# Weight operands of a Strassen-style gated block: made once and kept in DRAM, instead of made for each pair of token tiles

## The chip, the cores and the metric

The kernel runs on one core of a Trainium2 chip. The metric is the device time of one execution in microseconds (us), the median of several runs. Its engines work from instruction queues of their own and meet through semaphores: TensorE (PE, matmuls; PEld is its weight load), VectorE (DVE), ScalarE (ACT), GpSimd (POOL), and SyncE (SP), which here issues every DMA, in the order of its program.

## The reference

```python
xn = layernorm(x)                         # x: 2048 tokens x 512
q = k = elu(heads(xn @ Wqk + bqk))        # 16 heads of 32
v, u = silu(xn @ Wv + bv), silu(xn @ Wu + bu)
kv  = einsum('bhnd,bhne->bhde', k, v)     # over all tokens
out = layernorm(q @ kv) * ln_g + ln_b
s   = (u * out) @ Wo + bo
g   = silu((silu(xn @ w_gate.T) * (xn @ w_up.T)) @ w_down.T)   # 2048 hidden
return x + s * g
```

All is float32.

## The kernel before, in words

**Precision.** A float32 product is made of three matmuls in a rounded format: each operand is split into a high part (a rounding copy by ScalarE, `*_hi`) and a low part (the difference, by GpSimd for weights, `*_lo`), and hi·hi, hi·lo and lo·hi are added up in PSUM.

**Tiling.** The tokens come in four tiles of 512, worked on as two pairs (`p` = 0, 1). Within a pair each projection is done for 256 output features at once, as a *group*, by a 2 x 2 scheme with seven products (`run_group`, from line 1231): the weights' four quarter blocks and three needed sums of them give seven operands (A11, A12, A22, S1 to S4), the tokens' quarter blocks give seven more. A group is 7 products x 2 blocks x 3 matmuls = 42 matmuls. A pair has 20 groups: K0, K0+1 (keys), U0, U0+1, then eight couples gate(p, c), up(p, c). The values (V) are projected plainly at the start of a pair (`project_v`): 8 blocks of 128 tokens x 4 `k` x 3 matmuls. After the groups of couple c come the matmuls of `project_down` (48) for the couple before.

**Weights.** For each group SP loads 512 KB (`load_raw`, L298), GpSimd makes the sums (`weight_sums`, L430 to L435), ScalarE the four high parts (`weight_his`, L541 to L555), GpSimd the four low parts (`weight_los`, L444; each counts `w_split`). The operands lie in a ring of two slots, `wop_hi` and `wop_lo`; ScalarE may write a slot once TensorE has finished the products of the group two before (`prod_done`). The down projection's weights are split in the same way (`down_his` L574, `down_los` L461, counted by `d_split`), the values' weights by `wv_his` (L567) and `wv_los` (L455). All of this is done in both pairs, on the same weights.

**Between the pairs.** The order of every engine is written out by hand. In the last couple of pair 0 TensorE runs gate(0, 7), `project_down(6)`, up(0, 7), and then goes to `project_v(2, 0)` of pair 1, whose four `k` steps each wait for one part of the values' weights. GpSimd runs `weights(up(0, 7))`, `token_sums(1)` (L468, L470), `wv_los(1)`, `down_los(7)`. VectorE has the low parts of the next tokens (`x_op_los`, L857) between its additions for up(0, 7).

**SP's queue** in a couple c: load gate(p, c+1), load up(p, c+1), load the down weights of c+1; between them, transfers that swap activations out to DRAM and back. Its last loads ahead of the output stage are `w_o` (L382) and `y_dram[0]` (L384). ScalarE takes `w_o` in `wo_his` (L729), and its next instruction but the down weights' split is `snapshot(up(1, 7))` (L635), which TensorE's fifth product of that group waits for (`p1_done`).

Of the kernel before, what the change touches and what calls it, by code (L numbers as in the profile page):

```python
# [12 lines left out]
P = 128  # L13
# [19 lines left out]
def build(nc, x, xT, w_in, w_down, w_v, w_o, bqk, bu, bo, ln_g, ln_b, bv, outT):  # L33
# [13 lines left out]
    with ctx:  # L47
# [12 lines left out]
        g_dram = scratch("g_dram", (2, P, NK, TILE))  # L60

# [46 lines left out]
        wo_loaded = sem("wo_loaded")  # L108
        q_stored = [sem(f"q_stored{j}") for j in range(2)]
# [109 lines left out]
        def wv_of(tensor, p, k, columns=slice(0, TILE)):  # L219
# [4 lines left out]
        V_PIECES = [[(0, slice(0, TILE)), (1, slice(0, TILE)), (2, slice(0, TILE)), (3, own), (3, spill)]  # L224
                    for own, spill in ((slice(0, OP), slice(OP, TILE)), (slice(OP, TILE), slice(0, OP)))]
# [7 lines left out]
        def raw_v(p, k):  # L233
            return raw_slot(v_ring(p) + k // 2)[:, k % 2, :]
# [44 lines left out]
        def _(sp):  # L279
# [5 lines left out]
            def load_wv(p):  # L285
                r = v_ring(p)
                for n in range(2):
                    if p == 1:
                        sp.wait_ge(w_split, parts(r - 2 + n, 4))
                    sp.dma_start(raw_slot(r + n), w_v[:, 2 * n:2 * n + 2, :]).then_inc(w_loaded[(r + n) % 2], 16)  # L290

            def load_raw(gamma):
                if gamma > LAST:
                    return
                r = ring(gamma)

                sp.wait_ge(w_split, parts(r, 0) if gamma % NG == 0 else parts(r - 2, 4))
                sp.dma_start(raw_of(gamma), w_in[gamma % NG]).then_inc(w_loaded[r % 2], 16)  # L298

            def load_down(C):  # L300
                if C >= 1 and C < 2 * NCP:
                    sp.wait_ge(d_split, 2 * C)
                if C < 2 * NCP:
                    sp.dma_start(raw_down[:, :, :], w_down[C % NCP]).then_inc(d_loaded, 16)
# [17 lines left out]
            load_wv(0)  # L322
# [8 lines left out]

            for p in range(2):
                load_raw(group(p, U0))
# [5 lines left out]
                load_raw(group(p, U0 + 1))  # L339
                load_raw(gate(p, 0))  # L340
                store_q(p)
                load_raw(up(p, 0))
                store_u(p, 0)
                store_u(p, 1)
                for c in range(NCP):
                    if c < NCP - 1:
                        load_raw(gate(p, c + 1))
                        load_raw(up(p, c + 1))
# [22 lines left out]
                    if p == 1 and c % 2 == 0 and 2 <= c <= 6:  # L371
# [46 lines left out]
        def _(pool):  # L418
# [28 lines left out]
            def weights(gamma):  # L447
                if gamma <= LAST:
                    weight_sums(gamma)
                    weight_los(gamma)  # L450

            def wv_los(p):
                for n, (k, part) in enumerate(V_PIECES[p]):
                    pool.wait_ge(w_hi, parts(v_ring(p), n + 1))
                    pool.tensor_tensor(wv_of(wop_lo, p, k, part), raw_v(p, k)[:, part], f32(wv_of(wop_hi, p, k, part)),  # L455
                                       ALU.subtract).then_inc(w_split, 1)
# [22 lines left out]
            wv_los(0)  # L479
# [4 lines left out]
            for p in range(2):  # L484
                if p == 0:
                    token_sums(0)
                else:
                    weight_sums(group(1, K0))
                    weight_los(group(1, K0), range(0, 3))
                weight_los(group(p, K0), range(3, 4))  # L490
                for j in range(1, GATE0 + 2):
                    weights(group(p, j))
                down_los(NCP * p)
                weights(gate(p, 1))
                for c in range(1, NCP):
                    weights(up(p, c))
                    if c < NCP - 1:
                        weights(gate(p, c + 1))
                    elif p == 0:
                        token_sums(1)  # L500
                        wv_los(1)
                    down_los(NCP * p + c)
                    if p == 0 and c in (3, 5):
                        power(2 + c // 4)
                    if p == 1 and c % 2 == 1:
                        power(NT + c // 2)
# [12 lines left out]
        def _(act):  # L519
            def weight_his(gamma, which=range(4)):  # L520

                if gamma > LAST:
# [3 lines left out]
                p, j = gamma // NG, gamma % NG  # L526

                def free(n):
                    if j in (K0, K0 + 1):
                        act.wait_ge(v_ready, 2 * NB * (p + 1))  # L530
                    else:
                        act.wait_ge(prod_done, prods(gamma - 2, n))

                if 0 in which:
                    act.wait_ge(w_loaded[r % 2], 16 * raw_loads(r))
                    if j == K0:
                        if p == 1:
                            act.wait_ge(prod_done, prods(gamma - 1))
                    else:
                        free(5)  # L540
# [5 lines left out]
                if 2 in which:  # L546
                    if j > K0 + 1:
                        free(N_PROD)
# [3 lines left out]
                if 3 in which:  # L552
                    if j == K0:
# [3 lines left out]
            def wv_his(p, which=range(5)):  # L557
                r = v_ring(p)
                for n in which:
                    k, part = V_PIECES[p][n]  # L560
                    if n in (0, 2):
                        act.wait_ge(w_loaded[(r + k // 2) % 2], 16 * (1 if p == 0 else raw_loads(r - 2 + k // 2) + 1))
                    if p == 1 and n == 0:
                        act.wait_ge(prod_done, prods(gate(0, NCP - 1)))
                    if p == 1 and n == len(V_PIECES[p]) - 1:
                        act.wait_ge(prod_done, prods(up(0, NCP - 1), 6))
                    act.activation(wv_of(wop_hi, p, k, part), raw_v(p, k)[:, part], ACT.Copy).then_inc(w_hi, 1)  # L567

            def down_his(C):
                act.wait_ge(d_loaded, 16 * (C + 1))  # L570
                if C >= 1:
                    act.wait_ge(f_ready, 8 * C)
                for u in range(2):
# [46 lines left out]
            wv_his(0)  # L620
# [120 lines left out]
            for p in range(2):  # L741
# [31 lines left out]
                for c in range(1, NCP):  # L773
# [22 lines left out]
                    if p == 0 and c == NCP - 1:  # L796
                        x_op_his(range(1, 2))
                        wv_his(1, range(0, 4))
                        x_op_his(range(2, 3))
                        wv_his(1, range(4, 5))  # L800
                        x_op_his(range(3, 4))
# [361 lines left out]
        def _(pe):  # L1163
# [23 lines left out]
            def project_v(i, b):  # L1187
# [10 lines left out]
                for k in range(NK):  # L1198
                    if j == 0 and b == 0:
                        pe.wait_ge(w_split, parts(v_ring(p), k + 1 + k // 3))  # L1200
# [14 lines left out]
            def one_product(gamma, n, psum, op, xo, first):  # L1215

                pe.wait_ge(w_split, parts(ring(gamma), (1, 2, 3, 2, 1, 4, 3)[n]))
# [56 lines left out]
            def project_down(C):  # L1274

                c = C % NCP
                for n in range(8):
                    t, m = n // NK, n % NK
                    pe.wait_ge(h_split, 4 * C + 3 + t)
                    pe.wait_ge(d_split, 2 * C + 2)  # L1280
# [146 lines left out]
```

## Time and profile before

| | us |
|---|---|
| median of 3 runs (713.16 to 713.74) | 713.29 |
| the profiled execution, its time | 713.04 |
| the profiled execution, its span (first to last instruction) | 711.1 |

| engine | busy us | share of the span |
|---|---|---|
| PE | 697.0 | 98% |
| PEld | 580.8 | 82% |
| DVE | 450.3 | 63% |
| POOL | 402.7 | 57% |
| ACT | 319.3 | 45% |

The 16 DMA engines moved 73.54 MB, 103 GB/s over the span, at 29.2% of their time. The mean granted clock of TensorE is 0.995 of full speed. Matmuls overlap: one of 512 columns is shown with 0.39 us, and the next begins 0.23 us after it. Whether TensorE lost time is seen from gaps between starts and from the time an instruction stood waiting, not from the busy share.

### The profile page before, as it was taken

How to read it: one execution, taken by the hardware profiler on the slowest of the kernel's cores; microseconds unless marked ns; L12 is line 12 of the kernel's file. 1: busy time of each engine (PE TensorE's matmuls, PEld its weight loads, DVE VectorE, ACT ScalarE, POOL GpSimd, SP SyncE). 2: the span in 40 equal slices, each digit the busy share in tenths (PEclk: the TensorE clock that was granted, in tenths of full speed). 3: DMA queues.
4: the chain of work that ended last, by engine and by line, in shares of the span. 5: the costliest groups of instructions: out<-in, count | busy, mean ns of one | idle time of the engine just before them, and what ended most of it. 6: DMA issues, size and time to landing. Idle time of an engine off the chain costs nothing.

```text
span 711.1 us, 10186 instructions
## 1 busy us (share of the span) xinstructions
PE 697.0 (98%) x3722; PEld 580.8 (82%) x3722; DVE 450.3 (63%) x692; ACT 319.3 (45%) x560; POOL 402.7 (57%) x397
## 2 busy tenths in 40 slices
PE   6999999999999999998999999999999999999997
PEld 6887888888888888876888888888888888888786
DVE  6587346646665583678654375756586566758864
ACT  4769654343263445435388543344153414523340
POOL 4659797375654655537458777455754646423341
PEclk8999999999999999999999999999999999999999
DMA  6203531411201010203146350107102510433682
GB/s 206 76 30 127 191 122 37 177 32 64 85 31 59 30 60 31 81 10 103 30 148 231 108 196 30 60 31 265 60 31 65 202 60 30 147 119 114 251 297 109
DMA packets 21904, 73.54 MB, mean 103 GB/s; under 512 B 2784, under 2 KB 2784, under 8 KB 18912
## 3 DMA queue, kind: packets, MB, share of 16 engines
q1 hardware_dynamic: 21856, 72.89, 29.2%
q8 instruction: 31, 0.51, 0.3%
q14 instruction: 17, 0.14, 0.1%
HBM read 55.06 MB, written 17.83 MB: 103 GB/s over the span
## 4 chain that ended last, share of the span: by engine, by line
PE 90%; DVE 5%; POOL 2%; issue 1%; ACT 1%; DMA 1%; SPq 0%; POOLq 0%; DVEq 0%; ACTq 0%
PE bank L1166 28%; PE bank L1168 28%; PE bank L1167 28%; PE bank L1308 2%; POOL wop_lo L455 1%; PE bank L1258 1%; PE bank L1184 1%; PE bank L1317 1%; PE bank L1270 1%; DVE f L883 1%; DMA f<-in_x 1%; DVE xb_lo L1076 1%; DVE xb_lo L851 1%; PE bank L1173 1%; DVE xt_lo L872 1%
## 5 line engine op out<-in xcount | busy, mean ns | idle before, releaser
L444 POOL TENSOR_TENSOR wop_lo<-raw,wop_hi 128x512 fp32r<-128x512 f32 x80 | 82.9, 1036 | 136.7 <-ACT wop_hi L541 132.2
L1166 PE MATMUL bank<-xt_hi,wop_hi 128*128 128x512 f32 x352 | 137.1, 389 | 1.1 <-DVE u L918 1.1
L1167 PE MATMUL bank<-xt_lo,wop_hi 128*128 128x512 f32 x352 | 136.9, 389 | 0.0
L1168 PE MATMUL bank<-xt_hi,wop_lo 128*128 128x512 f32 x352 | 136.9, 389 | 0.0
L1053 DVE TENSOR_TENSOR f<-f,bank 128x512 f32<-128x512 f32 x112 | 77.0, 688 | 72.1 <-PE bank L1168 72.1
L1166 PE MATMUL bank<-xb_hi,wop_hi 128*128 128x512 f32 x272 | 107.5, 395 | 1.9 <-DVE hb L935 1.4
L1168 PE MATMUL bank<-xb_hi,wop_lo 128*128 128x512 f32 x272 | 105.9, 389 | 0.0
L1167 PE MATMUL bank<-xb_lo,wop_hi 128*128 128x512 f32 x272 | 105.9, 389 | 0.0
L444 POOL TENSOR_TENSOR wop_lo<-wsum,wop_hi 128x512 fp32r<-128x512 f32 x80 | 101.8, 1294 | 0.0
L1168 PE MATMUL bank<-h_hi,wd_lo 128*128 128x512 f32 x256 | 99.6, 389 | 0.0
L1166 PE MATMUL bank<-h_hi,wd_hi 128*128 128x512 f32 x256 | 99.6, 389 | 0.0
L1167 PE MATMUL bank<-h_lo,wd_hi 128*128 128x512 f32 x256 | 99.6, 389 | 0.0
L705 ACT ACTIVATE h_hi<-hb 128x512 fp32r<-128x512 f32 x64 | 38.9, 632 | 119.4 <-DVE hb L994 119.4
L461 POOL TENSOR_TENSOR wd_lo<-raw_down,wd_hi 128x512 fp32r<-128x512 f32 x32 | 41.4, 1316 | 73.1 <-ACT wd_hi L574 73.1
L1166 PEld LDWEIGHTS bank<-xt_hi,wop_hi 128*128 128x128 f32 x352 | 66.1, 188 | 15.3 <-DVE u L918 1.6
L1168 PEld LDWEIGHTS bank<-xt_hi,wop_lo 128*128 128x128 f32 x352 | 66.1, 188 | 13.8
L1167 PEld LDWEIGHTS bank<-xt_lo,wop_hi 128*128 128x128 f32 x352 | 66.1, 188 | 13.7
L935 DVE TENSOR_TENSOR g<-bank,u 128x512 f32<-128x512 f32 x54 | 37.3, 691 | 44.3 <-PE bank L1168 44.2
L1166 PEld LDWEIGHTS bank<-xb_hi,wop_hi 128*128 128x128 f32 x272 | 51.1, 188 | 13.0 <-DVE hb L935 1.9
L1168 PEld LDWEIGHTS bank<-xb_hi,wop_lo 128*128 128x128 f32 x272 | 51.1, 188 | 10.8
L1167 PEld LDWEIGHTS bank<-xb_lo,wop_hi 128*128 128x128 f32 x272 | 51.1, 188 | 10.0
L1168 PEld LDWEIGHTS bank<-h_hi,wd_lo 128*128 128x128 f32 x256 | 48.0, 188 | 10.0
(118 smaller groups left out, 1157.1 us busy)
## 6 DMA issues: line engine op xcount, KB each, us to landing
raw<-in_w_in SPq DMA_DIRECT2D x40, 512.0 KB, 3.7
raw_down<-in_w_down SPq DMA_DIRECT2D x16, 512.0 KB, 3.4
q_dram<-rb SPq DMA_DIRECT2D x4, 1024.0 KB, 4.9
ra<-q_dram SPq DMA_DIRECT2D x4, 1024.0 KB, 7.2
ra<-u_dram SPq DMA_DIRECT2D x4, 1024.0 KB, 4.8
y_dram<-ra SPq DMA_DIRECT2D x3, 1024.0 KB, 9.2
f<-in_x SPq DMA_DIRECT2D x8, 256.0 KB, 6.0
raw<-in_w_v SPq DMA_DIRECT2D x4, 512.0 KB, 6.0
```

The source lines that it names most:

```text
L444: pool.tensor_tensor(wop(wop_lo, gamma, op, ops), src, f32(wop(wop_hi, gamma, op, ops)), ALU.subtract)\
L455: pool.tensor_tensor(wv_of(wop_lo, p, k, part), raw_v(p, k)[:, part], f32(wv_of(wop_hi, p, k, part)), ALU.subtract).then_inc(w_split, 1)
L461: pool.tensor_tensor(wd_lo[:, u, :], raw_down[:, u, :], f32(wd_hi[:, u, :]), ALU.subtract)\
L705: act.activation(h_hi[:, i, :], hb[:, i, :], ACT.Copy).then_inc(h_rounded, 1)
L851: dve.tensor_tensor(xb_lo[i][:, :, tokens], half_of(ra, i)[:, :, tokens], f32(xb_hi[i][:, :, tokens]), ALU.subtract).then_inc(x_split, 1)
L872: dve.tensor_tensor(two(xt_lo, op), two(rb, op), f32(two(xt_hi, op)), ALU.subtract).then_inc(t_split, 1)
L935: return dve.tensor_tensor(dst, bank[psum][:, :], u[:, :], ALU.add)
L1053: dve.tensor_tensor(f[:, n, :], f[:, n, :], source, ALU.add).then_inc(f_added, 1)
L1166: pe.matmul(out, w[0], a[0], start=first, stop=False, skip_group_check=onto)
L1167: pe.matmul(out, w[0], a[1], start=False, stop=False, skip_group_check=onto)
L1168: return pe.matmul(out, w[1], a[0], start=False, stop=last, skip_group_check=onto)
L1308: last = pe.matmul(bank[4 + b][:, m * P:(m + 1) * P], half_of(ra, 0)[:, m, b * P:(b + 1) * P], kvblk[:, m, :], start=True, stop=True)
```

## The change

In pair 0 the operands are made as before, and SP then stores them: per group eight DMAs (four parts, high and low; three parts of 256 KB, one of 128 KB), per couple two of 512 KB for the down weights, and once two of 1 MB for the values' weights. In pair 1 nothing is summed or split: SP loads the same parts straight into the ring, each after the product that frees it, and TensorE waits for the loads. The work of ScalarE and GpSimd on weights goes in pair 1, and `load_raw`, `load_down` and `load_wv` with it. New waits: ScalarE waits for the store of the group two before ahead of writing its slot, and for the store of the down weights ahead of writing theirs.

```diff
+        def store_wv():
+            sp.wait_ge(w_split, parts(0, 5))
+            for lo, tensor in enumerate((wop_hi, wop_lo)):
+                sp.dma_start(wv_dram[lo]..., f32(tensor[:, 0:NK * TILE])).then_inc(wv_stored, 16)
+        def load_wv_parts(ks):
+            sp.wait_ge(wv_stored, 32)
+            for k in ks:
+                sp.wait_ge(prod_done, prods(gate(0, NCP - 1)) if k < NK - 1 else prods(up(0, NCP - 1), 6))
+                if k in (0, NK - 1):
+                    sp.wait_ge(ops_stored[k // (NK - 1)], 16 * 8 * (NG // 2))
+                for lo, tensor in enumerate((wop_hi, wop_lo)):
+                    sp.dma_start(f32(wv_of(tensor, 1, k)), wv_dram[lo][:, k, :]).then_inc(wv_loaded[k], 16)
+        def store_ops(gamma):
+            for n in range(4):
+                sp.wait_ge(w_split, parts(ring(gamma), n + 1))
+                for lo, tensor in enumerate((wop_hi, wop_lo)):
+                    sp.dma_start(part_in_dram(gamma, lo, n), f32(part_of(tensor, gamma, n)))...
+        def load_ops(gamma, which=(1, 0, 3, 2)):
+            ...
+            for n in which:
+                if j == K0 + 1 or j == K0 and n == 3:
+                    sp.wait_ge(v_ready, 2 * NB * 2)
+                else:
+                    sp.wait_ge(prod_done, prods(gamma - (1 if j == K0 else 2), (5, 4, 7, 6)[n]))
+            ...
+        def store_wd(c):
+            sp.wait_ge(d_split, 2 * (c + 1))
+            ...
+        def load_wd(c):
+            sp.wait_ge(f_ready, 8 * (NCP + c))
+            sp.wait_ge(wd_stored, 32 * NCP)
+            ...
+        def next_weights(gamma):
+            if gamma // NG == 0:
+                load_raw(gamma)
+                store_ops(gamma - 2)
+            else:
+                load_ops(gamma)
...
                     elif p == 0:
-                        load_wv(1)
-                        load_raw(group(1, K0))
+                        store_ops(gate(0, c))
+                        store_ops(up(0, c))
+                        store_wd(c)
+                        load_wv_parts(range(0, NK - 1))
+                        load_ops(group(1, K0), (1, 0))
                         sp.wait_ge(c22_done, up(0, c) + 1)
                         load_bv()
-                        load_raw(group(1, K0 + 1))
-                    load_down(NCP * p + c + 1)
+                        load_wv_parts(range(NK - 1, NK))
+                        load_ops(group(1, K0), (2, 3))
+                        load_ops(group(1, K0 + 1))
+                        load_wd(0)
+                    if p == 1 and c >= 1:
+                        load_wd(c)
...
-            sp.wait_ge(w_split, parts(ring(LAST), 4))
+            sp.wait_ge(w_split, parts(ring(up(0, NCP - 1)), 4))
             sp.dma_start(raw[:, :, :], w_o).then_inc(wo_loaded, 16)
... (ScalarE)
                 def free(n):
                     ...
                         act.wait_ge(prod_done, prods(gamma - 2, n))
+                        act.wait_ge(ops_stored[gamma % 2], 16 * 8 * (gamma // 2))
... (GpSimd: after token_sums(1))
-                        wv_los(1)
... (TensorE, project_v)
+                    if i == 2 and b == 0:
+                        pe.wait_ge(wv_loaded[k], 32)
... (TensorE, one_product)
+                    pe.wait_ge(ops_loaded[gamma % 2][part - 1], 32 * (gamma % NG // 2 + 1))
```

## Rows read from the trace of the kernel before

**Rows 1.** The page, part 1: busy us, share, instructions of each engine.
```profile
PE 697.0 (98%) x3722; PEld 580.8 (82%) x3722; DVE 450.3 (63%) x692; ACT 319.3 (45%) x560; POOL 402.7 (57%) x397
```
**Rows 2.** Waits of PE over the span: us in total, times, longest.
```profile
PE bank L1166 <- DVE hb L935: 1.4, 1, 1.4
PE bank L1166 <- POOL wop_lo L455: 1.2, 1, 1.2
```
**Rows 3.** Busy time by window: us, busy of PE to POOL, clock, DMA share, GB/s.
```profile
345.00:640.00 295.00, 295.00 (x1652) 247.76 (x1651) 184.54 (x294) 131.60 (x235) 170.89 (x175) 1.00 0.31 109
```
**Rows 4.** PE's timeline at the pair boundary: start, us, instruction, idle before.
```profile
319.09 0.39 PE L1168 MATMUL bank<-xt_hi,wop_lo 128*128 128x512 f32 x1
320.91 0.50 PE L1166 MATMUL bank<-xb_hi,wop_hi 128*128 128x512 f32 x1 [1.43 <-DVE hb L935]
...
326.04 0.50 PE L1166 MATMUL bank<-wop_hi,xb_hi 128*128 128x512 f32 x1 [1.18 <-POOL wop_lo L455]
```
**Rows 5.** POOL's timeline there.
```profile
314.52 2.42 POOL L470 TENSOR_TENSOR rb<-ra,rb 128x1024 f32<-128x1024 f32 x1 [12.41 <-DVE rb L866]
```
**Rows 6.** The chain that ended last, there: start, us, what.
```profile
316.94 3.05 POOL wop_lo L455 x2
```
**Rows 7.** DVE's timeline there.
```profile
316.11 4.14 DVE L857 TENSOR_TENSOR xb_lo<-ra,xb_hi 128x1024 fp32r<-128x1024 f32 x2
```
**Rows 8.** SP's timeline in pair 0: eight loads of 256 KB.
```profile
132.08 4.29 SPq L282 DMA_DIRECT2D rb<-in_x  x8
```
**Rows 9.** Windows around stores of 1 MB and 512 KB and those loads.
```profile
69.00:73.00 4.00, 4.00 (x21) 3.28 (x20) 1.37 (x3) 3.94 (x6) 4.00 (x4) 1.00 1.03 426
75.50:79.00 3.50, 3.50 (x17) 2.92 (x16) 0.84 (x2) 3.18 (x7) 2.48 (x4) 1.00 0.94 365
134.00:141.00 7.00, 7.00 (x32) 5.82 (x31) 6.19 (x10) 2.42 (x5) 0.53 (x1) 1.00 0.93 329
```
**Rows 10.** PE's timeline at the start.
```profile
10.02 0.66 PE L1184 MATMUL bank<-ident,f 128*128 128x128 f32 x4 [2.00 <-DVE f L883]
...
14.26 1.12 PE L1184 MATMUL bank<-ident,f 128*128 128x128 f32 x4 [0.30 <-DVE f L883]
```
**Rows 11.** Windows there, where the granted clock fell and rose.
```profile
12.00:12.50 0.50, 0.09 (x1) 0.00 (x0) 0.50 (x1) 0.50 (x2) 0.50 (x2) 0.55 1.09 357
...
18.50:19.00 0.50, 0.50 (x5) 0.50 (x4) 0.47 (x3) 0.00 (x0) 0.00 (x0) 0.62 1.13 410
```
**Rows 12.** SP's timeline ahead of the output stage.
```profile
624.85 0.33 SPq L382 DMA_DIRECT2D raw<-in_w_o  x1
```
**Rows 13.** ACT's timeline there.
```profile
630.07 1.67 ACT L729 ACTIVATE wop_hi<-raw 128x512 fp32r<-128x512 f32 x3 [3.15 <-DMA raw<-in_w_o]
636.50 1.15 ACT L574 ACTIVATE wd_hi<-raw_down 128x512 fp32r<-128x512 f32 x2 [4.76 <-PE bank L1168]
641.39 0.60 ACT L635 ACTIVATE p<-bank 128x512 f32<-128x512 f32 x1 [3.74 <-PE bank L1168]
```
**Rows 14.** The chain there: the first matmul of up(1, 7)'s fifth product.
```profile
645.43 0.23 PE bank L1166
```
**Rows 15.** ACT's timeline in pair 0: high parts of U0 and of gate(0, 1).
```profile
58.48 0.61 ACT L541 ACTIVATE wop_hi<-raw 128x512 fp32r<-128x512 f32 x1
...
98.21 0.62 ACT L541 ACTIVATE wop_hi<-raw 128x512 fp32r<-128x512 f32 x1
```
**Rows 16.** POOL's timeline: the last low parts of K0, U0 and gate(0, 0).
```profile
45.87 0.74 POOL L444 TENSOR_TENSOR wop_lo<-raw,wop_hi 128x256 fp32r<-128x256 f32 x1 [4.46 <-ACT wop_hi L555]
...
63.32 1.18 POOL L444 TENSOR_TENSOR wop_lo<-raw,wop_hi 128x256 fp32r<-128x256 f32 x1
...
81.17 0.75 POOL L444 TENSOR_TENSOR wop_lo<-raw,wop_hi 128x256 fp32r<-128x256 f32 x1
```
**Rows 17.** SP's timeline in pair 1: the last u store.
```profile
398.29 1.84 SPq L315 DMA_DIRECT2D u_dram<-g  x2
```
**Rows 18.** DVE's timeline: the write that this store must precede.
```profile
405.53 0.69 DVE L935 TENSOR_TENSOR g<-bank,u 128x512 f32<-128x512 f32 x1 [0.70 <-PE bank L1168]
```

More of the change, by code:

```diff
@@ L108, in build @@
         wo_loaded = sem("wo_loaded")
+        ops_stored = [sem(f"ops_stored{j}") for j in range(2)]
+        wv_stored = sem("wv_stored")
+        wd_stored = sem("wd_stored")
+        ops_loaded = [[sem(f"ops_loaded{j}_{n}") for n in range(4)] for j in range(2)]
+        wv_loaded = [sem(f"wv_loaded{k}") for k in range(NK)]
+        wd_loaded = sem("wd_loaded")
         q_stored = [sem(f"q_stored{j}") for j in range(2)]
@@ L295, in load_raw, with load_down @@
+            def load_raw(gamma):
                 r = ring(gamma)
-                sp.wait_ge(w_split, parts(r, 0) if gamma % NG == 0 else parts(r - 2, 4))
+                sp.wait_ge(w_split, parts(r, 0) if gamma == 0 else parts(r - 2, 4))
                 sp.dma_start(raw_of(gamma), w_in[gamma % NG]).then_inc(w_loaded[r % 2], 16)
[L300 to L304, printed above, removed]
+            def load_down(c):
+                if c >= 1:
+                    sp.wait_ge(d_split, 2 * c)
+                sp.dma_start(raw_down[:, :, :], w_down[c]).then_inc(d_loaded, 16)
@@ L447, in weights, with wv_los @@
             def weights(gamma):
[L448 to L455, printed above, removed]
+                weight_sums(gamma)
+                weight_los(gamma)
+            def wv_los():
+                for n, (k, part) in enumerate(V_PIECES):
+                    pool.wait_ge(w_hi, parts(0, n + 1))
+                    pool.tensor_tensor(wv_of(wop_lo, 0, k, part), raw_v(k)[:, part], f32(wv_of(wop_hi, 0, k, part)),
                                        ALU.subtract).then_inc(w_split, 1)
@@ L478, in _ @@
             power(0)
-            wv_los(0)
+            wv_los()
             power(1)
@@ L482, in _ @@
             weight_los(group(0, K0), range(0, 3))
-            for p in range(2):
-                if p == 0:
-                    token_sums(0)
-                else:
[L488 to L500, printed above, removed]
-                        wv_los(1)
[L502 to L506, printed above, removed]
+            token_sums(0)
+            weight_los(group(0, K0), range(3, 4))
+            for j in range(1, GATE0 + 2):
+                weights(group(0, j))
+            down_los(0)
+            weights(gate(0, 1))
+            for c in range(1, NCP):
+                weights(up(0, c))
+                if c < NCP - 1:
+                    weights(gate(0, c + 1))
+                else:
+                    token_sums(1)
+                down_los(c)
+                if c in (3, 5):
+                    power(2 + c // 4)
+            for s in range(NT):
+                power(NT + s)
             for k in range(NK):
@@ L552, in weight_his, with wv_his @@
                 if 3 in which:
-                    if j == K0:
+                    if gamma == K0:
                         free(N_PROD)
                     act.activation(wop(wop_hi, gamma, A22, 1), c1[:, OP:2 * OP], ACT.Copy).then_inc(w_hi, 1)
-            def wv_his(p, which=range(5)):
-                r = v_ring(p)
+            def wv_his(which=range(5)):
                 for n in which:
-                    k, part = V_PIECES[p][n]
+                    k, part = V_PIECES[n]
                     if n in (0, 2):
[L562 to L567, printed above, removed]
+                        act.wait_ge(w_loaded[k // 2], 16)
+                    act.activation(wv_of(wop_hi, 0, k, part), raw_v(k)[:, part], ACT.Copy).then_inc(w_hi, 1)
             def down_his(C):
+                if C >= NCP:
+                    return
                 act.wait_ge(d_loaded, 16 * (C + 1))
```

97 lines of the change are left out of this document (61 added, 36 removed).

## The prediction, made before the changed kernel was run

> **What bounds the kernel now.** I read the page's busy shares first. TensorE is busy for 697.0 of 711.1 us [rows 1]. Then PE's own waits over the span: outside the start the two longest are 1.4 and 1.2 [rows 2]. From 345 to 640 us, nearly all of pair 1, PE is busy in every microsecond, while ACT has 131.6 us of work in 295 and POOL 170.9 [rows 3]. So the work that the change takes from ACT and POOL in pair 1 hides under TensorE already. What can be won is only what TensorE waits for, and of that the change touches the pair boundary: PE's starts there step from 319.09 to 320.91 and stop again until 326.04 [rows 4]. From 319.09 to 326.04 there are 16 steps; at 0.23 us each (the chain's piece, [rows 14]) they need 3.7 us and took 6.95, so the boundary loses about 3.3 us. That is the most that can be gained; the question is what the new queue does.
>
> **Removed in pair 1.** 20 groups of sums and splits, 8 down splits, one V split: worth nothing, the cover is TensorE's unbroken work [rows 3]. The boundary's wait for `wv_los` (1.2 us [rows 2]) goes too, but the loads take its place.
>
> **Step 1, the boundary.** SP works in order. Ahead of `load_wv_parts` stands `store_wd(7)`, which waits for `d_split` of the last down weights. GpSimd makes these after `token_sums(1)`, whose last operation runs from 314.52 to 316.94 [rows 5]. In the kernel before, the two operations of the same size that followed took 3.05 us [rows 6], slowed by VectorE's L857 pair, which took 4.14 us beside them [rows 7]; the two of `down_los(7)` now meet the same pair. So `d_split` is full at 320.0. (So the 1.4 us wait for VectorE's sum, behind that pair, stays as well.) TensorE is ready for V's first block at 322.3 (320.91 and six steps [rows 4]).
>
> From 320.0 SP issues, in this order: 2 stores of wd (1.05 MB), k = 0, 1, 2 (6 loads, 1.57 MB), K0's parts 1 and 0 (4 loads, 1.05 MB), bv (0.26 MB), and then k = 3 (2 loads, 0.52 MB). Block 0 of V needs all four k. Issuing costs 4.29/8 = 0.54 us each for loads of this size [rows 8]: 15 take about 8 us. Bytes cost more. Rates: 426 GB/s for long rows, 365 for stores of 512 KB, 329 for loads of 256 KB, the three windows in this order [rows 9]. The fixed part: w_o's 1.05 MB was issued at 624.85 and used at 630.07 [rows 12, 13], 5.2 us, less 1.05/0.42 = 2.5 leaves 2.7 us. So k = 3 lands at 320.0 + 2.7 + 1.05/0.42 + 3.41/0.329 = 320.0 + 2.7 + 2.5 + 10.4 = 335.6. TensorE used k = 3 at 326.04 [rows 4], so the step costs 9.5 us. Bounds: if only issue counts, 320.0 + 8 + 2.7 = 330.7, 4.7 us; at 0.30 MB/us instead of 0.329 it is 336.6, 10.6 us. I take 9.5, as the byte rate is the nearest row. The floor of the step is above zero: even at 0.43 us an issue (5.6 us for 13, two less if wd is left out) plus 2.7 k = 3 lands at 328.3.
>
> **Step 2, the clock.** At the start PE had 2.0 us of idle before 10.02 and short bursts after it [rows 10], and the granted clock fell to half (2.4 to 1.2 GHz) at about 12.1 [rows 11]. It rose at about 18.8, after work without a break from 14.26 [rows 10, 11]. At the boundary TensorE would be idle from 322.3, do three bursts of 0.7 us as k = 0, 1, 2 land (about 327 to 332), and be idle again until 335.6. That is longer than the idle at the start, so I let it restart at half clock and stay for the same 4.6 us; half of that is lost, 2.3 us. Bounds: nothing, to 3.4 us (half of the whole low stretch). The Trainium skill says this too (TensorE: Matmul & The Clock Gate, "HAM oscillation — how this bites in real kernels"): a wait for a DMA between bursts sends the next burst back to half rate. By that rule the total is as below; with a clock that holds it would be 2.3 us less. The trace agrees, for the start.
>
> **Step 3, the output stage.** w_o was issued at 624.85, when the last group's split was done [rows 12]. Now SP first passes `load_wd(7)`, which waits for `project_down(14)`, done at 636.45 (ACT's split waited for the same, 636.50 [rows 13]). Then 2 loads of 512 KB and w_o, 2.1 MB: 636.5 + 2.7 + 2.1/0.42 = 644.2. ScalarE takes w_o before `snapshot(up(1, 7))`: its three copies (1.67 us [rows 13]) end at 645.9, the snapshot (0.60) at 646.5 instead of 642.0 [rows 13]. TensorE's fifth product of the group began at 645.43 [rows 14] and needs it: 1.2 us later. Bounds 0.5 to 2.5 (0.33 to 0.43 MB/us, and y_dram[0] queued behind 2.1 MB more). VectorE's later chain shifts with it.
>
> **Step 4, pair 0's stores.** They add 1 + 8 issues a group (about 4.5 us of SP) and 1.83 MB, 5.1 us at 365 GB/s, in groups of 9.5 to 20 us of TensorE. The tightest places: K0's parts are split at 46.6 [rows 16]; raw U0 and eight stores, 2.36 MB, land at 46.6 + 2.7 + 6.5 = 55.8; ACT writes that slot at 58.48 [rows 15], 2.7 us to spare. gate(0, 0) is split at 81.9 [rows 16], but its stores queue up: from 64.5, when U0 is split [rows 16], three raw loads, q, u and the stores of U0, U0+1 and gate(0, 0) are 11.3 MB, landed at 64.5 + 2.7 + 11.3/0.365 = 98.2, against ACT's 98.21 [rows 15]: no wait or a slight one on ACT, which has some 2 us before TensorE's fifth product of up(0, 0) would feel it. Cost 0, bounds 0 to 3.
>
> **Step 5, pair 1's loads.** Each part is asked for when the group two before frees it, one group (9.5 us) or one group and `project_down` (20 us) ahead of its use; 1.83 MB take 5.6 us plus 2.7. The narrowest place is another: u's last store, issued at 398.29 [rows 17], now follows up(1, 0)'s loads and the first u store, and it lands at (398.3 - 1.5, the end of U0+1) + 2.7 + 2.6/0.42 = 405.7 against VectorE's write at 405.53 [rows 18]; that write is wanted by TensorE's last product 1.9 us later. Cost 0, bounds 0 to 2. The bytes of a couple, 4.7 to 7.9 MB in 30 us, are within 10 MB.
>
> **Sum.** 9.5 + 2.3 + 1.2 = +13.0 us on the profiled 713.04: 726.0. The median of the runs was 0.25 above that execution: 726.3.
>
> **Rivals.**
> A, the other side: the V loads do arrive in time, and the boundary's waits go. The point of decision is `d_split`: full before about 311, so that SP's fifteen issues and 12.9 us of bytes end by 325, it would free 3.3 us: 710.0. For it: VectorE's and GpSimd's slowdown of each other goes with `wv_los`. Against: GpSimd comes to those weights only at 316.94, behind `token_sums(1)` [rows 5]. 3%.
> B, the boundary is mild: issue rate rules and the clock holds, +4.7 + 1.2: 719.2. For it: rates up to 426 GB/s [rows 9]. Against: those are for long rows. 12%.
> C, the queue also fills elsewhere: steps 4 and 5 at their upper bounds, +3 +2 on the sum, 731.3. For it: margins of nothing at 98.2 and 405.7. Against: the slack behind each of them. 12%.
> D, small transfers don't overlap. The Trainium skill (DMA: Bandwidth & Descriptors, "Bandwidth", Measured) asks for DMAs of 1 MiB or more and has the fixed 2 us paid by each. Worked from rows as a mechanism here: each 256 KB would take 2.7 + 0.8 = 3.5 us by itself, eight stores 28 us against at most 20 us a group, and pair 0 alone would grow by about 14 us in each of 18 groups (they have 14 on average now), to some 960. Against it: eight such loads were issued in 4.29 us [rows 8] and moved at 329 GB/s [rows 9]. By that rule, the trace disagrees. 1%.
> E, what is hidden stays hidden, all of it: no change, 713.3. It needs the same early `d_split` and an early w_o. 2%.
>
> **Chances.** The forecast 70%, with its own range 722 to 730; A 3, B 12, C 12, D 1, E 2. The range 719 to 731.5 leaves out A, D, E and parts of B and C. Within 0.2% (1.4 us) is what a measurement can't tell from no change: faster 3%, same 2%, slower 95%.
>
> **What would show it.** PE's waits should have a new first entry at V's first block, on a DMA into wop, 8 to 12 us in all, with the clock at half in the window behind it. SP's stores of wd should be issued at about 320, k = 3's loads some 7 us later, landing at 335 or so. ACT's snapshot of up(1, 7) should follow `wo_his` at once. ACT and POOL should lose some 60 and 130 us of work, TensorE's 345 to 640 stretch should be as full as before. Wrong it would be if wd's stores were issued well before 320, if the loads landed before 329, or if PE showed new waits inside pair 0.

## The result, and the profile after

The changed kernel takes 729.1 us (median of 4 runs, 728.19 to 731.5) against 713.5 for the kernel before beside it: ratio 1.0224, 95% interval 1.0198 to 1.0249, slower by 15.6 us. A second comparison gave 730.4 against 712.2, 1.0254 (1.0226 to 1.0283). The profiled execution took 728.85 us, 15.8 more than that of before; its span is 727.1. The forecast was 726.3 in a range of 719 to 731.5.

The page of the changed kernel: busy times, and the DMA queue.

```profile
PE 701.8 (97%) x3722; PEld 581.9 (80%) x3722; DVE 445.3 (61%) x692; ACT 269.7 (37%) x459; POOL 223.1 (31%) x216
...
DMA packets 69713, 152.21 MB, mean 209 GB/s; under 512 B 8096, under 2 KB 18336, under 8 KB 66464
...
q1 hardware_dynamic: 69664, 151.56, 59.4%
```

Against [rows 1] ACT lost 50 us of work and POOL 180 (the prediction had some 60 and 130). DMA bytes doubled. None of the saved work is seen in the time; what TensorE waited for is. PE's waits over the span:

```profile
PE bank L1237 <- DMA wop_lo<-wv_dram: 10.5, 3, 6.6
...
PE bank L1237 <- ACT p L710: 1.7, 1, 1.7
...
PE bank L1237 <- DVE hb L1006: 1.4, 1, 1.4
...
PE bank L1347 <- issue: 0.3, 1, 0.3
```

The 1.2 us on `wv_los` of [rows 2] are gone; three waits for DMAs took their place. PE's timeline at the pair boundary, for [rows 4] (first: the last of up(0, 7)'s products; then the starts of V's k = 0, 2 and 3; then the first matmul at full rate):

```profile
319.49 0.50 PE L1237 MATMUL bank<-xb_hi,wop_hi 128*128 128x512 f32 x1 [1.43 <-DVE hb L1006]
...
327.71 0.77 PE L1237 MATMUL bank<-wop_hi,xb_hi 128*128 128x512 f32 x1 [6.56 <-DMA wop_lo<-wv_dram]
...
331.57 0.80 PE L1237 MATMUL bank<-wop_hi,xb_hi 128*128 128x512 f32 x1 [0.92 <-DMA wop_lo<-wv_dram]
...
336.25 0.80 PE L1237 MATMUL bank<-wop_hi,xb_hi 128*128 128x512 f32 x1 [3.02 <-DMA wop_lo<-wv_dram]
...
340.25 0.49 PE L1237 MATMUL bank<-wop_hi,xb_hi 128*128 128x512 f32 x1
```

SP's timeline there (start, us, what it issued): nothing before `d_split`, then wd, V's k = 0 (k = 1, 2 and K0's parts stand between), bv and k = 3.

```profile
319.99 0.32 SPq L351 DMA_DIRECT2D wd_dram<-wd_hi  x1
320.35 0.43 SPq L351 DMA_DIRECT2D wd_dram<-wd_lo  x1
320.90 0.72 SPq L322 DMA_DIRECT2D wop_hi<-wv_dram  x1
...
327.82 0.60 SPq L383 DMA_DIRECT2D u<-in_bv  x1
328.53 0.44 SPq L322 DMA_DIRECT2D wop_hi<-wv_dram  x1
329.01 0.46 SPq L322 DMA_DIRECT2D wop_lo<-wv_dram  x1
```

Windows (columns as in [rows 3]: the window, its length, busy time of PE, PEld, DVE, ACT and POOL, granted clock, DMA share, GB/s): some 17 us at half clock at the boundary (two of its windows are shown), then most of pair 1. There PE is as full as in [rows 3] but for 1.8 us, the stall of 0.3 us and the wait for the snapshot of up(1, 7), although POOL has 5 us of work left.

```profile
324.00:332.00 8.00, 3.37 (x7) 2.10 (x8) 1.78 (x3) 5.97 (x8) 0.00 (x0) 0.50 0.94 302
...
334.00:340.00 6.00, 3.75 (x9) 2.99 (x10) 1.29 (x2) 0.63 (x1) 0.00 (x0) 0.50 0.29 107
340.00:342.00 2.00, 2.00 (x10) 1.62 (x9) 0.07 (x1) 0.00 (x0) 0.00 (x0) 0.89 0.00 0
360.00:660.00 300.00, 298.16 (x1663) 249.57 (x1661) 181.89 (x300) 84.23 (x139) 5.35 (x6) 1.00 0.60 212
```

**Where the time went.** Both kernels run the same 2832 matmuls of products and V in the same order, so the start of the n-th in one can be taken from the n-th in the other. This offset (after less before, us) is flat except in a few places, and its steps add up to the whole difference. The last column is a second profile of the same changed kernel (experiment 10).

| place | step | in the second profile |
|---|---|---|
| start, up to U0+1 | -1.4 | +0.8 |
| rest of pair 0, with all its stores | 0.0 | 0.0 |
| boundary, to V's k = 3 | +11.6 | +11.7 |
| the same block at half clock | +1.9 | +1.5 |
| first accumulation of kv in pair 1 | +0.6 | 0.0 |
| gate(1, 0), last product, behind additions that wait for the u store | +0.3 | +2.3 |
| from there to up(1, 7) (the stretch of [rows 3]) | 0.0 | 0.0 |
| up(1, 7)'s fifth product | +1.8 | +1.4 |
| the rest, to the end | +1.1 | +0.1 |
| sum | 16.0 | 17.8 |

The boundary and the wait at up(1, 7) repeat within 0.4 us; the start and the places around the accumulation differ from run to run. (kv is accumulated twice in each pair, once for each token tile: ahead of gate(p, 0) and ahead of up(p, 0).)

### The profile page after: what moved, and what is told of

The parts are those of the page before. It is cut to its first block, busy times and chain, and to the rows that moved or that the text cites. A ratio compares the mean times of both kernels' runs of the same rounds, so it can differ in the third digit from the quotient of the medians.

```text
span 727.1 us, 10188 instructions
## 1 busy us (share of the span) xinstructions
PE 701.8 (97%) x3722; PEld 581.9 (80%) x3722; DVE 445.3 (61%) x692; ACT 269.7 (37%) x459; POOL 223.1 (31%) x216
## 4 chain that ended last, share of the span: by engine, by line
PE 86%; DVE 5%; ACT 3%; POOL 2%; DMA 2%; SPq 1%; issue 1%; DVEq 0%; POOLq 0%; ACTq 0%
PE bank L1237 27%; PE bank L1238 27%; PE bank L1239 27%; PE bank L1388 2%; PE bank L1335 1%; DMA wop_lo<-wv_dram 1%; PE bank L1397 1%; PE bank L1347 1%; DVE xb_lo L922 1%; DVE xb_lo L1147 1%; POOL wd_lo L546 1%; DVE f L954 1%; SPq L322 1%; DMA f<-in_x 1%; DVE stats L885 1%
## 5 line engine op out<-in xcount | busy, mean ns | idle before, releaser
L507 POOL TENSOR_TENSOR rstd<-veps,half 128x4 f32<-128x4 f32 x8 | 8.5, 1063 | 343.7 <-DVE veps L899 343.7
L1238 PEld LDWEIGHTS bank<-xt_lo,wop_hi 128*128 128x128 f32 x352 | 66.1, 188 | 13.6
L530 POOL TENSOR_TENSOR wop_lo<-raw,wop_hi 128x512 fp32r<-128x512 f32 (+1 forms) x40 | 41.3, 1032 | 60.4 <-ACT wop_hi L618 56.0
L1237 PEld LDWEIGHTS bank<-h_hi,wd_hi 128*128 128x128 f32 x256 | 48.0, 188 | 10.0
```

The lines of the kernel that those rows point to most:

```text
L507: pool.tensor_tensor(rstd[:, :], veps[:, :], half[:, :], ALU.pow).then_inc(ln_rstd, 1)
L530: pool.tensor_tensor(wop(wop_lo, gamma, op, ops), src, f32(wop(wop_hi, gamma, op, ops)), ALU.subtract)\
L1237: pe.matmul(out, w[0], a[0], start=first, stop=False, skip_group_check=onto)
L1238: pe.matmul(out, w[0], a[1], start=False, stop=False, skip_group_check=onto)
```

## The experiments

Each is told as an edit of the changed kernel, unless it says otherwise. The kernel before beside them took 713.5 (1 to 4), 712.6 (5 to 8), 712.2 (9 and 10) and 712.4 us (11 and 12).

**1. wd's stores behind V's loads.** SP no longer waits for `d_split` ahead of the loads.

```diff
-                        store_wd(c)
                         load_wv_parts(range(0, NK - 1))
                         load_ops(group(1, K0), (1, 0))
                         sp.wait_ge(c22_done, up(0, c) + 1)
                         load_bv()
                         load_wv_parts(range(NK - 1, NK))
+                        store_wd(c)
```

> Only change against the changed kernel: store_wd(7) stands behind the loads of the values' weights (k = 0 to 3) instead of ahead of them. Theory (SP's queue is held at the split of the last down weights, full at 320.0): k = 0, 1, 2 are issued near 300 and landed before TensorE comes to V at 321; bv and k = 3 are issued from 319.5 to 321 and land near 325, so at most one wait of about 2 us is left at V and the clock stays at full: 729.1 - 11.6 - 1.9 + 0.4 = about 716. Rival (the burst of bytes of many small loads at the boundary is what takes the time, whatever stands ahead of it): waits of 5 us and more at V stay, 721 or more.

Measured: 718.7 us (717.89 to 719.64), ratio 1.0076 (1.0054 to 1.0099). One line moved takes 10.4 of the 15.6 us away. SP issued k = 0 to 2 at 302.4 to 304.8 and TensorE did not wait for them. It did wait for k = 3: its loads stand behind bv's, which waits for TensorE's last product (`c22_done`). PE's timeline, then the window behind it:

```profile
328.51 0.50 PE L1237 MATMUL bank<-wop_hi,xb_hi 128*128 128x512 f32 x1 [2.35 <-DMA wop_lo<-wv_dram]
```

```profile
329.00:332.00 3.00, 3.00 (x9) 2.36 (x8) 1.29 (x2) 3.00 (x5) 0.00 (x0) 0.50 0.55 215
```

The expectation that the clock would hold was wrong: after 2.35 us of waiting it was at half for about three us. Between matmuls 1271 and 1292 the offset steps by 2.75 us, of which some 1.6 is the clock. So the 13.6 us of the boundary (-1.4 to 12.2) are `store_wd(7)` at the head of the queue for the greater part. The rest comes of what still stands ahead of k = 3, K0's parts and bv's wait; experiment 7 moves both, and the wait goes.

**2. k = 3's loads right behind k = 0 to 2.** wd's stores stay in front.

```diff
                         load_wv_parts(range(0, NK - 1))
+                        load_wv_parts(range(NK - 1, NK))
                         load_ops(group(1, K0), (1, 0))
                         sp.wait_ge(c22_done, up(0, c) + 1)
                         load_bv()
-                        load_wv_parts(range(NK - 1, NK))
```

> Only change: k = 3 of the values' weights is loaded straight behind k = 0, 1, 2, ahead of K0's two parts and bv; store_wd(7) stays ahead of all of them. Theory (the bytes queued ahead of k = 3 set its landing, 0.33 MB/us): 1.31 MB less ahead of it, 4.0 us earlier, 725.1. Rival 1 (the issue on SP sets it): 5 issues less, 2.7 us, 726.4. Rival 2 (landing is set by something else, as the read back of stored data): no change, 729.

Measured: 726.25 us (724.84 to 727.1), 1.018 (1.0156 to 1.0204). The waits are now two, none at k = 3:

```profile
PE bank L1237 <- DMA wop_lo<-wv_dram: 7.5, 2, 6.3
```

The boundary costs 9.8 us (0.57 to 10.32) instead of 13.6: 3.8 less for four loads and bv, 1.3 MB, taken from in front of k = 3, which is 1.3/0.329 = 4.0 at the byte rate of [rows 9] and 5 x 0.54 = 2.7 at the issue rate of [rows 8]. The offset lies with the first and the median (2.8 less) with the second, so this run doesn't tell the two rates apart. The 6.3 us before k = 0 are left: the wait for `d_split` and the first loads' own time.

**3. w_o ahead of the last down weights.**

```diff
+                    if p == 1 and c == NCP - 1:
+                        sp.wait_ge(w_split, parts(ring(up(0, NCP - 1)), 4))
+                        sp.dma_start(raw[:, :, :], w_o).then_inc(wo_loaded, 16)
                     if p == 1 and c >= 1:
                         load_wd(c)
```

> Only change: w_o is loaded in the last couple of pair 1 ahead of load_wd(7) instead of behind it. Theory (ScalarE's snapshot of up(1, 7) stands behind the copies of w_o): PE's wait of 1.7 us for the snapshot goes, and what follows it in the output stage, 0.4 us: 727.0. Rival (y_dram[0], 1 MB behind the down weights' loads, is what the output stage waits for): under 0.5 us, 728.7.

Measured: 726.87 us (726.4 to 727.11), 1.0189 (1.0164 to 1.0215), 2.2 less. In the changed kernel ACT's timeline has (wo_his, then the snapshot)

```profile
657.99 1.67 ACT L804 ACTIVATE wop_hi<-raw 128x512 fp32r<-128x512 f32 x3 [17.99 <-DMA raw<-in_w_o]
659.56 0.58 ACT L710 ACTIVATE p<-bank 128x512 f32<-128x512 f32 x1
```

with w_o issued at 650.35, behind `load_wd(7)` at 649.51; in this one

```profile
644.35 1.68 ACT L805 ACTIVATE wop_hi<-raw 128x512 fp32r<-128x512 f32 x3 [3.16 <-DMA raw<-in_w_o]
655.66 0.60 ACT L711 ACTIVATE p<-bank 128x512 f32<-128x512 f32 x1 [9.64 <-PE bank L1240]
```

The snapshot waits for TensorE again instead of for a load, and the offset has no step at up(1, 7). Step 3's chain is confirmed.

**4. TensorE kept at work while it waits.** Products of the identity, whose result nobody reads, ahead of V's k steps.

```diff
                     if i == 2 and b == 0:
+                        if k == 0:
+                            pe.wait_ge(f_added, 8 * (NCP - 1))
+                        keep_warm((40, 0, 12, 22)[k])
                         pe.wait_ge(wv_loaded[k], 32)
```

> Only change: while TensorE waits for k = 0, 2 and 3 of the values' weights it multiplies the identity by itself 40, 12 and 22 times (into a PSUM bank that is free), so that it is not idle. Theory (the clock fell to half in the wait and cost 2.0 us of matmuls from 336.25 to 340.25): the clock stays at 1.0, the loads land as before, 727.1. Rival (the low clock costs nothing, since other waits take it up): 729.

Measured: 731.67 us (730.64 to 731.76), 1.0255. The clock held, but 40 and 22 products are longer than the waits and delayed V themselves. The next run has fewer.

**5. The same with 28, 0, 10, 16.**

> As the run before it, with 28, 10 and 16 products of the identity (0.23 us each, as that run's trace shows: 9.20 us for the first 40), so that they end before the parts land, after 6.4, 2.3 and 3.7 us. Theory (the low clock after the wait costs 2 us): granted clock 1.0 through V, 727.2. Rival (it costs nothing of itself): 729.

Measured: 730.49 us (729.43 to 732.22), 1.0248. Boundary 12.6 us (1.21 to 13.78), still with k = 3 held up by the products, and 3.9 us lost at the accumulation of kv. The 727.2 expected didn't come, and the run doesn't say what the clock is worth; experiments 9 and 10 compare it side by side.

**6. The u stores ahead of up(1, 0)'s loads.** For step 5, the place that the prediction called the narrowest.

```diff
+                if p == 1:
+                    store_u(p, 0)
+                    store_u(p, 1)
                 next_weights(up(p, 0))
-                store_u(p, 0)
-                store_u(p, 1)
+                if p == 0:
+                    store_u(p, 0)
+                    store_u(p, 1)
```

> Only change against the changed kernel: in pair 1 the two u stores are issued ahead of up(1, 0)'s loads instead of behind them. Theory (the last u store lands behind 1.8 MB of loads and 1 MB of the first u store, and VectorE's write into g waits for it): VectorE's wait of 2.5 us and TensorE's steps of 1.0 us in gate(1, 0) go, up(1, 0)'s loads start some 3 us later and are still in time: 728.1. Rival: the loads for up(1, 0) are late instead, a new DMA wait of TensorE at up(1, 0), 730 or more.

Measured: 729.81 us (727.96 to 731.24), 1.0242: no difference in the medians. In the changed kernel's two profiles the write of [rows 18] waits 2.54 and 4.48 us for `u_dram<-g`, and TensorE, behind it, 0.3 and 2.1; in experiments 1 to 5 and 9 TensorE's step there is 0 to 1.6. Here DVE doesn't wait and that step is gone, but the 1 us expected of it doesn't show in the total. The waits in question are DVE's, in the changed kernel and in its second profile:

```profile
420.10 1.47 DVE L1006 TENSOR_TENSOR g<-bank,u 128x512 f32<-128x512 f32 x2 [2.54 <-DMA u_dram<-g]
```

```profile
423.35 1.29 DVE L1006 TENSOR_TENSOR g<-bank,u 128x512 f32<-128x512 f32 x2 [4.48 <-DMA u_dram<-g]
```

The step at the accumulation of kv, a wait of 0.62 us that ends with "issue" as in the changed kernel, stays: it is not the u store's doing.

**7. Everything moved at once.** Experiments 3 and 6, and at the boundary:

```diff
-                        store_wd(c)
                         load_wv_parts(range(0, NK - 1))
-                        load_ops(group(1, K0), (1, 0))
+                        load_wv_parts(range(NK - 1, NK))
                         sp.wait_ge(c22_done, up(0, c) + 1)
                         load_bv()
-                        load_wv_parts(range(NK - 1, NK))
+                        load_ops(group(1, K0), (1, 0))
+                        store_wd(c)
```

> The changed kernel with four orders of SP changed: store_wd(7) behind the values' weights and K0's first parts, k = 3 ahead of bv and of K0's parts, w_o ahead of load_wd(7), the u stores of pair 1 ahead of up(1, 0)'s loads. Theory (all of the loss is in SP's order): nothing is left of the waits at V but VectorE's sum (1.4 us), nothing in gate(1, 0), nothing at the snapshot; the kernel before lost 1.3 us more at V's k = 3: 712.2 against 713.5. Rival (each mended wait lets another of the same size through, as 152 MB of DMA against 74 load the machine throughout): 715 or more.

Measured: 711.57 us (12 runs, 709.75 to 712.69), ratio 0.9985 (0.9969 to 1.0000). The whole loss is gone and about 1 us beside it. TensorE waits for no DMA; the boundary is 1.46 us shorter than before (offset 0.29 to -1.17), which is `wv_los`'s 1.2 us for the greater part. But 1.2 us are lost again at the accumulation of kv.

**8. And GpSimd made to wait.** With the edit below too, GpSimd waits for VectorE's split of the tokens before `down_los(7)`.

```diff
                     token_sums(1)
+                    pool.wait_ge(x_split, 2 * NB + 4)
                 down_los(c)
```

> As e6_all, and GpSimd waits with down_los(7) for VectorE's four x_op_los, so that the two don't run beside each other. Theory (they slow each other: 4.1 us for VectorE's pair, 4.5 us for GpSimd's two, against 2.4 and 2.6 alone): VectorE's pair takes 2.4 us, its sum for up(0, 7) comes 1.7 us earlier and TensorE's last wait of 1.4 us at the boundary goes: 1.4 us less than e6_all, 710.8. Rival (the pair is slow for another reason): the same time as e6_all.

Measured: 711.12 us (12 runs, 709.6 to 713.32), 0.9986 (0.9970 to 1.0002). In the profile the boundary is 2.4 us shorter than before, since VectorE's pair, in experiment 7

```profile
316.41 4.13 DVE L933 TENSOR_TENSOR xb_lo<-ra,xb_hi 128x1024 fp32r<-128x1024 f32 x2
```

and here

```profile
315.52 3.03 DVE L934 TENSOR_TENSOR xb_lo<-ra,xb_hi 128x1024 fp32r<-128x1024 f32 x2
```

no longer runs beside `down_los`, and TensorE's 1.43 us wait behind it fell to 0.32. The Trainium skill (SBUF — State Buffer, "Who interferes with whom") has a VectorE operation with both inputs in SBUF contend with a GpSimd operation that reads SBUF; the two profiles agree, at 1.1 us a pair. VectorE's pair was expected at 2.4 us; it still meets the end of `token_sums(1)`. In the medians the 1.1 us is not seen (0.45, within the spread).

**9 and 10. The clock, measured beside the changed kernel.** Products 24, 0, 7, 10, and the changed kernel itself, on the same chip.

> The changed kernel with 24, 0, 7 and 10 products of the identity ahead of V's four k steps, each product 0.23 us, so that TensorE works while the loads are under way and the fillers end before the loads do. My theory: the clock holds at full rate through the boundary, no k step begins later than its loads land, and the boundary costs 1.8 us less than in the changed kernel run beside it (11.6 instead of 13.5); the median should be 1.8 us lower than that kernel's. Rival: the fallen clock hid under the waits for the loads, or the clock wasn't what cost the time: the same median as the changed kernel, within 0.5 us.

> The changed kernel once more, beside the kernel with fillers on the same chip, to compare the two. Theory: 15.6 us above the kernel before, as in the first comparison, within 1 us; the steps at the boundary (13.5 us) and at the output stage (1.9 us) come out the same, while the start and the accumulation of kv in pair 0 differ by up to 1.5 us. Rival: if the start and accumulate_kv belong to the change, their steps (-1.4 and +0.7 us) come out the same too.

Measured: 730.17 (727.54 to 731.88) and 730.36 us (727.98 to 732.77): no difference in the medians, so the 1.8 us expected in the total didn't come. The changed kernel is 18.2 above the kernel before this time, and not within 1 us of 15.6 as expected. In the profiles the boundary costs 11.2 us (0.54 to 11.77) with the products and 13.2 (0.82 to 14.02) without: there the clock is worth 2.0 us, against 1.8 expected. PE's timeline with the products, ahead of k = 3, which now begins at the full rate:

```profile
334.25 2.39 PE L1244 MATMUL bank<-ident 128*128 128x128 f32 x20
...
337.80 0.50 PE L1237 MATMUL bank<-wop_hi,xb_hi 128*128 128x512 f32 x1 [1.16 <-DMA wop_lo<-wv_dram]
```

Then, in the profiled execution, the gain is lost 90 us later, in its waits:

```profile
PE bank L1350 <- issue: 2.7, 1, 2.7
```

L1350 is the matmul of the accumulation of kv. After it the clock fell to half (0.50 at 428 to 430 us), and the offset rose by 4.7 us there. Experiment 5 shows the same, 2.1 us and 3.9. In the changed kernel the stall was 0.3 and, in the second profile, nothing. Nine of the eleven profiles of kernels with the new traffic had one, 0.3 to 2.7 us, in this loop (the expectation below says ten); the one profile of the kernel before had none. What is it?

**11 and 12. The stall without a semaphore.** The kernel of experiment 7 with part transfers of 16 columns (it leaves out the rest of each part, so pair 1 works on wrong operands), and the kernel before with four copies in each pair that nobody needs:

```diff
                 load_raw(up(p, 0))
+                for j in range(4):
+                    sp.dma_start(copies[4 * p + j], w_in[j]).then_inc(copied, 16)
```

> The best kernel so far (the order of its queue changed, 711.6 us beside 712.6 for the kernel before), with every store and load of a group's parts cut to 16 of 512 (or 256) columns: the same number of transfers, waits and instructions, about 1/25 of their bytes (the operands of pair 1 are then not those of the reference). What is tested: in nine of ten profiles of the changed kernel and its variants TensorE stood 0.3 to 2.7 us without a semaphore in the small matmuls of the accumulation of kv, and in none of the kernel before. Theory: the bytes do it. The DMA engines are nearly full there (share 0.9), and TensorE takes its instructions fastest there (128 matmuls in 1.3 us), so its instructions come late. Then no such stall is left in the profile, and the time is about 1 us less, 710.6. Rival: the number of transfers or TensorE's program does it, or chance: a stall of 0.3 us or more stays, and the time stays at 711.6.

> The kernel before, with four copies of 512 KB from DRAM to DRAM that nobody reads, issued in each pair behind the load for up(p, 0), so that the DMA engines are full when TensorE accumulates kv. Theory (full DMA engines delay TensorE's instructions where they are densest): a stall of 0.3 to 2.7 us without a semaphore appears in those small matmuls, and the median rises by 0.3 to 3 us. Rival: traffic alone does nothing to TensorE, no such stall, the same time within 0.3 us (the copies end before the loads queued behind them are wanted, which is one group later).

Measured: 710.68 us (12 runs, 709.27 to 712.45), 0.9978 (0.9967 to 0.9990), no stall, and no step at the accumulation where experiment 7 had 1.2. By itself that shows little: the two intervals overlap, and two of the eleven profiles with full transfers had no stall either. And 716.06 us (9 runs, 713.87 to 717.88), ratio 1.0044 (1.0026 to 1.0061): slower by 3.6 us in the medians and 3.1 by the ratio, at or above the top of what was expected. PE's timeline of the latter, the first accumulation of pair 0 and of pair 1, 128 matmuls each:

```profile
85.30 0.96 PE L1274 MATMUL bank<-f,ra 128*32 128x32 f32 x89
88.01 0.55 PE L1274 MATMUL bank<-f,ra 128*32 128x32 f32 x39 [1.75 <-issue]
...
399.82 1.26 PE L1274 MATMUL bank<-ra,f 128*32 128x32 f32 x125
402.43 0.25 PE L1274 MATMUL bank<-ra,f 128*32 128x32 f32 x3 [1.35 <-issue]
```

The offset to the kernel before has two steps, +2.0 and +1.6, there and nowhere else but at the start. What differs there is the traffic. The window of the first half of this, in the kernel before (DMA share 0.03)

```profile
84.00:86.00 2.00, 2.00 (x135) 1.85 (x135) 1.23 (x3) 1.04 (x2) 0.94 (x2) 1.00 0.03 8
```

and with the copies (0.94):

```profile
84.00:86.00 2.00, 2.00 (x88) 1.49 (x89) 1.28 (x2) 0.73 (x1) 1.92 (x3) 1.00 0.94 359
```

So full DMA engines alone make the stall, in an otherwise unchanged kernel. The page has a queue of its own for instructions (`q8`, 31 packets, 0.51 MB: 16 KB each). In experiment 4, whose edit adds instructions to TensorE and to no other engine, it has one packet more:

```profile
q8 instruction: 32, 0.52, 0.3%
```

Experiment 5's profile has 32 too, and the others, 9 with the fewest added products among them, have 31. So q8 carries TensorE's instructions; no row names its engine. In the kernel before, one of its packets is in the window from 80.50 to 80.75 us (packets, MB, share):

```profile
q8 instruction: 1, 0.02, 28.6%
```

With the copies none is there; the first comes in the window from 85.50 to 85.75, 5.0 us later where TensorE's program is 1.2 later:

```profile
q8 instruction: 1, 0.02, 23.2%
```

More closely, the two packets start at 80.64 and 85.57 us, and TensorE starts again at 88.01, 2.4 us after the second. For the stall in pair 1 they start at 393.22 and 400.07, 6.9 us later where the program is 3.1 later, and TensorE starts again at 402.43. In the changed kernel the packet is at 408.24 and TensorE again at 410.48 (PE's timeline below), in experiment 9 at 423.20 and 425.56, in 7 at 395.37 and 397.79: 2.2 to 2.4 us each time.

```profile
408.87 1.26 PE L1347 MATMUL bank<-ra,f 128*32 128x32 f32 x125
410.48 0.25 PE L1347 MATMUL bank<-ra,f 128*32 128x32 f32 x3 [0.35 <-issue]
```

In the kernel before, 2.4 us after its packet is 83.0, and TensorE reaches the place of the first stall (the 90th matmul) only at 84.88: a margin of 1.8 us, and no wait. With the copies the packet comes 3.7 us later counted from the program (5.0 less 1.2), which is more than the margin. In pair 1 the margin is 2.2 us and the packet again 3.7 us later. TensorE's own instructions arrive by DMA, late when the engines are full, and 256 instructions (128 matmuls and their weight loads) in 1.3 us is where they run out. The Trainium skill (Runtime: NRT & Kernel Launch, "Instruction fetch mechanics") describes this refill in 16 KiB blocks and calls its cost mostly hidden. The block size agrees with the page; that it is hidden holds for the kernel before, and not for these, with a DMA share of 0.9 there.

## Why the prediction was right or wrong

Direction, place and cause were right, and the range held; the size was 2.6 us too small (13.0 against 15.6). The start differs from run to run and gave 1.4 us back by chance in the first profile. Without it the steps add up to some 17 us in both profiles, so for what the change itself does the forecast was about 4 us too small.

- **What is removed, worth nothing:** right. From up(1, 0) to up(1, 7) the offset doesn't move, though ACT and POOL have far less to do.
- **Step 1, 9.5 us:** 11.6. The mechanism was right (experiment 1), and two terms were mis-sized. `d_split` was put at 320.0; on before's clock it came at 321.4 (319.96 + 1.42), since GpSimd's two operations took 4.50 us beside VectorE's pair and not the 3.05 of [rows 6]. POOL's timeline:

```profile
315.46 4.50 POOL L546 TENSOR_TENSOR wd_lo<-raw_down,wd_hi 128x512 fp32r<-128x512 f32 x2
```

  The 3.05 was from `wv_los`, which met the same pair, but only its end. And from `d_split` to k = 3's first matmul it took 16.3 us against the 15.6 summed from bytes. 1.4 + 0.7 is the miss. Issue and bytes are mixed in it: SP's fifteen issues took 9.5 us and not 8, and k = 3's first matmul came 6.8 us after the last of them, where the bound by issue alone had 2.7.
- **Step 2, 2.3 us:** 1.9 and 1.5 in two profiles, 2.0 by experiments 9 and 10. The low stretch at the start gave the right size. The Trainium skill's rule (TensorE: Matmul & The Clock Gate, "HAM oscillation — how this bites in real kernels"), that a burst after a wait for a DMA starts at half rate, held here too, and in experiment 1 behind a wait of 2.35 us. In experiment 5 a shorter one for the same loads, 1.68 us, left the clock at full.
- **Step 3, 1.2 us:** 1.8 at the fifth product (1.4 in the second profile), and 0.4 in the two products after. The chain was the one named (experiment 3). (The prediction's own numbers, 646.5 less 645.43, give 1.1 and not 1.2.) SP issued `load_wd(7)` at 649.51, on before's clock 636.4, as forecast (636.5). The term that was short is the transfer: w_o's copies began at 657.99, 8.5 us later, where 2.7 + 2.1/0.42 = 7.7 had been allowed.
- **Step 4, 0:** right for the waits that were named; every one of them stayed hidden, and pair 0 from the fourth group to the boundary costs nothing in both profiles. What was not named, late instructions, cost 0.6 to 1.4 us in pair 0 of experiments 1, 2 and 3.
- **Step 5, 0 with an upper bound of 2:** mis-sized. The u store was the narrow place, as said, and TensorE lost 0.3 us behind it in one profile and 2.1 in the other. The term that was wrong is the landing of that store, put at 405.7: DVE's write could start only at 420.10 and 423.35, on before's clock 407.4 and 409.3. The slack that was named behind the write was there and took up the rest of both delays. Late instructions added 0.6 in the first.
- **Rival A**'s point of decision was rightly read: with the wait for `d_split` out of the way (experiment 7) the boundary does get shorter than before, by 1.46 us. Its 3.3 us don't come, as VectorE's 1.43 us wait stays.
- **Rival B** fails on both counts: k = 3 was used 4 us later than SP's issues alone account for, and the clock fell. **C**'s sum, 731.3, is nearer the median than the forecast, but not for its reasons: of its 3 us in pair 0 nothing came, and of its 2 at step 5 came 0.3 and 2.1 in the two profiles.
- **Rival D**, by which small transfers don't overlap, is refuted: fifteen were issued in 9.5 us, and they moved at 302 GB/s (324 to 332 us).

## What to carry to other kernels

A queue that issues in order is only as early as its first wait: a store that waits for late work, put ahead of loads that are wanted next, cost 10 us here, and behind them no wait was left to it. Look too at what the engine that takes a load has queued behind it, as ScalarE had the snapshot behind w_o. Taking work from engines that don't bound the kernel gains nothing by itself; the best order of this change is about 1 us better than before, with an interval that reaches no difference, at twice the DMA bytes.

## What the runs showed of the hardware

- TensorE's instructions come by DMA in 16 KB packets and arrive late when the engines are full: stalls of 0.3 to 2.7 us where its instructions are shortest. That traffic alone makes them is shown by the copies in experiment 12 (3.1 us of stalls in the profile, 3.6 in the median); that it is the instructions that are late is read from the packets' times.
- The granted clock fell to half after waits of TensorE of 2.13 us (experiment 5), 2.35 (1) and 2.69 (9), and stayed at full through waits of 1.43 and 1.18 in the kernel before [rows 4], 1.68 (5) and 1.75 (12).
- A DMA issue took SP 0.32 to 0.47 us mostly, and 0.6 to 1.2 for some of the fifteen at the boundary, where many had just been issued.
- A VectorE pair took 4.13 us beside GpSimd's and 3.03 with a shorter overlap; GpSimd's two operations took 4.50 and 3.38 (experiment 8).
- Unexplained: the first matmul of V starts between 14.5 and 20.0 us in profiles of kernels whose start is the same. With it the runs of one kernel spread by 3 to 5 us.
